# Six unread products ahead of the first keys, and VectorE's first copy ahead of the statistics, in a four-block transformer kernel on eight cores

**Profile.** The page is one execution under the profiler, slowest core; times in us unless marked ns, Lnnn a source line. Parts: engine busy times, 40 slices in busy tenths (PEclk is TensorE's granted clock), DMA queues, the critical chain, the costliest instruction groups (busy, mean ns, idle before and its releaser), DMA issues.

```text
span 172.9 us, 2664 instructions; the slowest of 8 cores (169.4 to 172.9 us)
## 1 busy us (share of the span) xinstructions
PE 158.2 (91%) x900; PEld 124.2 (72%) x900; DVE 106.1 (61%) x320; ACT 65.7 (38%) x207; POOL 10.4 (6%) x23
## 2 busy tenths in 40 slices
PE   0889799999999997899999998988998999999992
PEld 0577689889997665456886785456777779989990
DVE  4145564596424563888959995744648624829764
ACT  2004407943205653597039103107336404612220
POOL 5020020000010001100020002000001001000000
PEclk9999999999999999999999999999999999999999
DMA  5999999996005999000000000110010000000001
GB/s 129 228 276 309 234 366 320 320 371 246 11 0 134 246 238 328 28 0 4 2 0 0 0 0 11 50 42 28 34 38 0 6 0 0 0 0 4 0 0 61
DMA packets 5988, 17.55 MB, mean 102 GB/s; under 512 B 692, under 2 KB 2776, under 8 KB 5592
## 3 DMA queue, kind: packets, MB, share of 16 engines
q1 hardware_dynamic: 5256, 16.61, 32.6%
q10 hardware_dynamic: 720, 0.79, 1.6%
HBM read 16.61 MB, written 0.78 MB: 101 GB/s over the span
## 4 chain that ended last, share of the span: by engine, by line
PE 77%; DMA 8%; DVE 7%; ACT 3%; issue 2%; ACTq 1%; SPq 0%; DVEq 0%
PE psum L508 70%; DMA x_loaded<-in_x_in 4%; DMA rel_rows<-room_late_tile 3%; PE psum L677 3%; DMA room_late_tile<-rel_rows 2%; PE psum L533 2%; DVE residual_rows_tile L1438 1%; DVE room_late_tile L1409 1%; ACT room_probs_tile L966 1%; PE psum L797 1%; ACT room_late_tile L1036 1%; ACT room_late_tile L1048 1%; DVE bn_stats_tile L1096 1%; DVE room_probs_tile L1152 1%; ACTq L1062 1%
## 5 line engine op out<-in xcount | busy, mean ns | idle before, releaser
L508 PE MATMUL psum<-normed_columns_tile,w_slot 128*128 128x128 f32 x256 | 31.2, 277 | 0.0
L508 PEld LDWEIGHTS psum<-normed_columns_tile,w_slot 128*128 128x128 f32 x256 | 30.0, 192 | 0.9 <-issue 0.7
L508 PE MATMUL psum<-w_slot,hidden_columns_tile 128*128 128x256 f32 x128 | 30.1, 382 | 0.5 <-DVE residual_rows_tile L1438 0.5
L944 ACT ACTIVATE hidden_columns_tile<-psum,packed_weights 128x128 f32<-128x128 f32 x64 | 18.4, 370 | 28.4 <-PE psum L508 28.3
L508 PEld LDWEIGHTS psum<-w_slot,hidden_columns_tile 128*128 128x128 f32 x128 | 23.4, 190 | 4.5 <-issue 1.8
L1438 DVE SCALAR_TENSOR_TENSOR residual_rows_tile<-psum,gates_tile,residual_rows_tile 128x256 f32<-128x256 f32 x30 | 14.0, 482 | 3.8 <-PE psum L508 3.1
L508 PE MATMUL psum<-spline_weights,room_late_tile 128*128 128x256 f32 x64 | 14.7, 382 | 0.1
L487 POOL TENSOR_TENSOR rstd_tile<-rstd_tile,minus_half 128x1 f32<-128x1 f32 (+1 forms) x12 | 7.0, 584 | 119.4 <-DVE rstd_tile L1103 119.4
L508 PEld LDWEIGHTS psum<-spline_weights,room_late_tile 128*128 128x128 f32 x64 | 11.8, 190 | 2.0 <-issue 0.5
L508 PE MATMUL psum<-packed_weights,normed_columns_tile 128*128 128x512 f32 (+3 forms) x40 | 10.7, 393 | 1.2 <-ACT normed_columns_tile L886 1.2
L1261 DVE SCALAR_TENSOR_TENSOR x_tile<-psum,gates_tile,x_tile 128x256 f32<-128x256 f32 x8 | 3.9, 483 | 11.8 <-PE psum L508 11.8
(11 more groups left out here) (178 smaller groups left out, 230.1 us busy)
## 6 DMA issues: line engine op xcount, KB each, us to landing
w_slot<-in_units SPq DMA_DIRECT2D x16, 512.0 KB, 9.0
packed_weights<-in_packed SPq DMA_DIRECT2D x1, 2711.5 KB, 27.0
spline_weights<-in_spline_w SPq DMA_DIRECT2D x2, 1024.0 KB, 21.9
packed_weights<-in_packed SPq DMA_DIRECT2D x3, 256.0 KB, 7.0
packed_weights<-in_packed SPq DMA_DIRECT2D x1, 512.0 KB, 11.6
rel_rows<-room_late_tile SPq DMA_DIRECT2D x2, 255.0 KB, 4.4
ctx_columns<-in_ctx_t ACTq DMA_DIRECT2D x2, 128.0 KB, 3.9
packed_weights<-in_packed SPq DMA_DIRECT2D x2, 128.0 KB, 3.6
```

Source lines behind the costliest of these rows:

```text
L508: return pe.matmul(o, a, b, start=start, stop=stop)
L944: last = nc.scalar.activation(HID[t][n % 2][:, h, :], hidden(t, n)[:, h, :], ACT.Relu, bias=bias[:, h:h + 1])
```

**Old kernel.**

| what | value |
|---|---|
| time, median of 3 runs | 173.63 us (173.56 to 174.45) |
| time of the profiled execution | 174.59 us |
| its span (core 6, the slowest) | 172.9 us |
| spans of cores 0 to 7 | 169.4, 171.4, 169.5, 171.4, 171.2, 169.6, 172.9, 172.3 us |
| mean granted clock of cores 0 to 7 | 0.999, 0.999, 0.997, 0.996, 0.999, 0.996, 1.000, 1.000 |
| TensorE busy | 158.2 us (91% of the span) |
| VectorE busy | 106.1 us (61%) |
| ScalarE busy | 65.7 us (38%) |
| the chain of work that ended last | TensorE 77%, DMA 8%, VectorE 7%, ScalarE 3% |

**Task.**

```python
x = x + jnp.tanh(g_xattn[0]) * _L0_xattn_ref(_layernorm(x, axis=-1), ctx_1024, mask, Wq, Wk, Wv)   # block a
x = x + jnp.tanh(g_ffn[0])   * _L0_ffn_ref(_layernorm(x, axis=-1), ...)      # b: 4 experts
x = x + jnp.tanh(g_xattn[1]) * _L1_xattn_ref(_layernorm(x, axis=-1), ctx_1024, ...)   # c: 8 heads, splines
x = x + jnp.tanh(g_ffn[1])   * _L1_ffn_ref(_layernorm(x, axis=-1), ...)      # d and f: attention, 16 experts

def _L0_xattn_ref(h1, h2, mask, Wq, Wk, Wv):        # block a, where the change acts
    Q = jnp.einsum('bnd,hd->bnh', h1, Wq)
    K = jnp.einsum('bmd,hd->bmh', h2, Wk)
    V = jnp.einsum('bmd,od->bmo', h2, Wv)
    E = jnp.einsum('bnh,bmh->bnm', Q, K)
    E = jnp.where(mask == 0, jnp.float32(-10000000000.0), E)
    A = jax.nn.softmax(E / math.sqrt(HID), axis=2)
    return jnp.einsum('bnm,bmo->bno', A, V)
```

**Change tried.** TensorE's program gets a new first step. It waits until the identity matrix is made and multiplies it by itself six times into a part of PSUM that nobody reads. In VectorE's order the copy of the first keys goes ahead of the statistics of the first tile of x, and the two steps that prepare the mask change places.

```diff
@@ ORDER
     "PE": """
-        keys_a fold_a a_turn/0 values_a a_turn/1 a_scores/0 a_scores/1 a_probs/0 a_probs/1 a_values/0 a_values/1
+        first_idle keys_a fold_a a_turn/0 values_a a_turn/1 a_scores/0 a_scores/1 a_probs/0 a_probs/1 a_values/0 a_values/1
...
     "DVE": """
-        iota a_stats/0 keys_a a_stats/1 a_norm/0 a_norm/1 fold_a a_mask/1 a_mask/0 a_scores/0 a_scores/1 a_factor/0
+        iota keys_a a_stats/0 a_stats/1 a_norm/0 a_norm/1 fold_a a_mask/0 a_mask/1 a_scores/0 a_scores/1 a_factor/0
@@ TensorE's program
+            def first_idle():
+                pe.wait_ge(ident_made, 1)
+                for _ in range(6):
+                    mm(PS[1][:, 3, 0:P], ident[:, :], ident[:, :])
+
...
             take_turns("PE", {
-                "kan_idle": kan_idle, "scores_idle": scores_idle, "heads_idle": heads_idle,
+                "first_idle": first_idle, "kan_idle": kan_idle, "scores_idle": scores_idle, "heads_idle": heads_idle,
```

**Forecast.** The prediction took TensorE on the slowest core, busy nearly to the end behind a fold opened by VectorE's late copy, as the bound: 173.6 - 0.3 - 0.1 for cores with longer gaps = 173.2 us, range 171.6 to 173.9.

**Effect.** Faster: a run takes 0.73% less time than it did.

In a comparison of 42 executions of each kernel, side by side, the median with the change is 173.26 us and that of the kernel before 174.05 us. The ratio of the two kernels is 0.9927, with a 95% interval of 0.9907 to 0.9948: 0.73% faster, 0.0073 x 174.05 = 1.3 us. Executions in the chip's slower state are left out of this and every other ratio here, but not out of the two medians, which lie only 0.8 us apart.

What follows compares the result with a forecast made beforehand.

Steps and rivals of the forecast that it cites:

- six products take 1.45 us and leave 1.5 us idle: Head of TensorE's program: unread products begin at 1.4 us, about 0.24 us each, end at 2.9 us, 1.5 us idle before keys.
- the products raise the clock for neither keys nor fold: First keys and fold on TensorE: after 1.5 us of idleness the unread products were expected to leave the clock level unchanged.
- the copy ahead of the statistics is worth 0.3 us: Ahead of the fold on core 6: VectorE's copy starts about 8.26 us, fold about 8.8 instead of 9.12, 0.3 us off.
- The sum's last 0.1 us, for cores with longer gaps: Last term of the forecast sum: 0.1 us more off the time, for the cores with longer gaps.
- either theory: Old order with filled pause: ratio about 0.994 if the pause lets the clock fall, 1.000 if it has nothing to do with it.
- where the level rises in the fold, up to 1.8 us more go, because of the shorter gap: Fold on slow cores: a shorter gap ahead might raise the clock, up to 1.8 us; near 172.0 us, four chances in ten.
- TensorE is busy to the end, so what is won at the head reaches it: From the fold on: TensorE is busy nearly to the end, so the 0.3 us should reach the end.
- The prediction had the normed rows ready ahead of the fold's end: Block a: statistics move back to about 8.7 us, first normed rows end near 10.7 instead of 10.55, before the fold's end.
- the later place of its statistics: Block a: late statistics of x hold the first transposes on cores with a fast fold, 174.6 us; slower overall 0.07.

**Why the time came out as predicted and the reasons did not.**

The prediction gave 173.2 us and the change measured 173.26 us. That the two agree is luck: the forecast was a gain of 0.4 us taken from a time of 173.6 us, while the kernel before took 174.05 us beside the changed one. The ratio of 0.9927 is a gain of 1.3 us, three times the sum; the two medians differ by 0.8 us, twice the sum.

**The main cause.** The six unread products keep TensorE busy from 1.45 to 4.38 us, right up to the first keys, and its clock rises to the upper level during the keys instead of during or after the fold. In the trace of before the fold took 3.65 to 3.75 us on four cores of eight and 1.97 us on the other four; in the trace after, 1.96 to 2.00 us on all eight. The keys went from 3.46 to 3.78 us down to 2.05 to 3.35 us. The time is that of the slowest of eight cores, so a fold that is slow on half of them counts: in the profiled execution of before, the four cores with the slow fold had spans of 171.4 to 172.9 us, the others 169.4 to 169.6 us and once 171.2 us. The first transposes behind the fold began at a median of 11.40 us over the eight cores, where they began at 12.49 us. The core median, taken over the spans of single cores whose mean granted clock was at least 0.9935, fell from 170.9 us to 169.6 us, as much as the time; these two come from different comparisons, and side by side on another chip it was 170.8 and 169.9 us. The products alone, without the new order of VectorE, lowered the core median by 1.2 us; the order alone by 0.3 us; half of the products with the new order not at all.

**Step: six products take 1.45 us and leave 1.5 us idle. Wrong, and it decided the rest.** The profile's row for the keys counts x8 in 3.78 us, and this was read as eight products of 0.47 us. The code has four there (two chunks of the contraction by two halves of the output). Each f32 product is two instructions in the trace; the after trace shows the six as x12. So the 0.24 us worked out for a product of half the columns was the price of one instruction, and six products take 2.93 us. The idle time ahead of the keys is 0 to 0.5 us.

**Step: the products raise the clock for neither keys nor fold. Wrong for six, and right for what the prediction believed six to be.** With three products, which end at 3.1 us and leave 0.8 to 1.4 us idle, the keys stayed at 3.78 us on six cores, the fold at 3.73 us or more on the same number, and the ratio was 0.9989 (0.9960 to 1.0019). The mechanism was judged rightly, from a duration that was half of the true one. The Trainium skill, page "TensorE: Matmul & The Clock Gate", section "What's actually happening", puts it as "the default state is throttled, and activity releases the throttle". The runs agree: the same 128-column instruction took 0.24 us at the head of the program and 0.13 us behind the keys.

**Step: the copy ahead of the statistics is worth 0.3 us. Borne out alone, its part in company open.** With VectorE's new order alone, which includes the exchange of the two mask steps, the core median fell by 0.3 us; the ratio of 0.9978 (0.9944 to 1.0011) holds 1. The sum's last 0.1 us, for cores with longer gaps, was not measured by itself.

In company something else appeared that the prediction had no term for. With the products and the old order the time didn't fall: ratio 0.9996 (0.9966 to 1.0025), although the core median fell by 1.2 us and the transposes began at 11.36 us, as early as with the whole change. 41% of that kernel's core spans had a mean clock under 0.9935, against 6% for the kernel before beside it, and the slowest core was one of them in 10 executions of 11. One such core is seen at the head. The keys ended at 6.7 us, the old order held VectorE's copy behind x until 8.72 us, TensorE idled for 2.55 us, the granted clock fell from 1.00 to 0.50, and the fold took 3.47 us.

It is not shown that the new order pays by preventing this. In the same execution two cores idled at that place for 2.46 and 3.21 us and kept their clock, and two fell only near 117 us. In all profiled executions, three cores that fell in the first 21 us had means of 0.989 or 0.990, and four that fell between 115 and 121 us had 0.986 or 0.987; by this mark, which rests on seven cases, 30 of the 36 low core spans, with 0.988 or less, fell late. With the whole change TensorE idles too: up to 2.08 us for the weights of the fold and up to 2.62 us for the normed rows, and in a second profiled execution one core fell from 1.00 to 0.50 at 13 us, behind such a wait of 1.99 us. Filling the pause of the old order with unread products made the fold fast on all eight cores and brought the share to 12%, against 20% beside it, but its ratio of 0.9980 (0.9933 to 1.0027) can't be told from either theory. Why the clock fell so often with the products and the old order, and so why the products were seen to shorten the whole kernel only together with the new order, stays open.

**Step: where the level rises in the fold, up to 1.8 us more go, because of the shorter gap. Size right, cause wrong.** The fold did get 1.8 us shorter on the slow cores. The shorter gap isn't the reason: with VectorE's new order alone the fold stayed at 3.75 us or more on five cores of eight, after the same 0.61 us of idle time that preceded a fold of 1.97 us on another core.

**Step: TensorE is busy to the end, so what is won at the head reaches it. Half right.** The prediction had the normed rows ready ahead of the fold's end. With the fast fold they are not: on core 6 the fold ends 3.3 us earlier, but the transposes wait 1.22 us for x and its statistics, and begin only 1.9 us earlier. What holds them there is x itself, and not the later place of its statistics, by which the prediction said that the change could end slower. With the statistics taken from the context, which is there at about 4.5 us, the ratio was 0.9836 (0.9775 to 0.9898, from four executions) and the core median 1.3 us lower still. About as much again as the change gained is held by x and the work on it.

**What to carry to other kernels.**

Count the instructions of a row against the products in the code before you price a new one: here an f32 product is two instructions, and the error of a factor of two turned "right up to the keys" into "1.5 us too short". Unread work ahead of the first real product pays when it lasts until that product begins, and brought nothing that could be seen when it ended 0.8 to 1.4 us early. Then look at what waits behind the now faster stage: here the data of the next stage gave back part of the gain. With eight cores and the slowest one counting, compare a stage on all cores, as a delay on half of them is mostly a delay of the kernel. And when single cores get faster and the kernel doesn't, look for the clock of the slowest core before crediting or blaming the edited stage.

**What the runs showed of the hardware that was not expected.**

- The printed granted clock doesn't show a low level at the start. It reads 1.00 in the first 13 us of core 6 before, where the eight instructions of the fold took 3.75 us. It read 0.50 only after a fall from the upper level, where the same eight took 3.47 us. At the head of a program the duration of a known instruction is the better reading of the level.
- Nearly equal histories gave different levels. With VectorE's order alone, six cores had keys of 3.78 us and 0.61 us of idle time behind them, and the start of the keys doesn't sort them: with starts at 3.96 and 4.52 us the fold took 1.97 us, with starts at 3.86, 4.19, 4.34 and 4.55 us it took 3.75 or 3.77 us. A single profile of a single core can't judge such a change.
- The length of the idle time just before doesn't tell whether the clock falls. With the products alone, TensorE idled for 3.21 us on one core and kept 1.00, and on another for 2.55 us and fell to 0.50. With the whole change, a core fell to 0.50 near 116 us with only 0.77 us of idle time ahead of it, in a place that the change doesn't touch, and became the slowest core.
- The kernel before has low mean clocks as well (15 of 232 and 25 of 128 core spans in the two comparisons). Where it fell in them isn't known: its only profiled execution shows no such fall, though TensorE idles for 1.33 and 0.88 us at the same place in block d on two of its cores.
